# Taking the depthwise 3x3 convolution of the upper 128 channels from TensorE to VectorE

### Which function is being tuned?

```python
xz = x @ w_in.T                          # x: group-normalised, (2, 64, 64, 128); D_INNER = 256
xi, z = jnp.split(xz, 2, axis=-1)
xc = jnp.transpose(xi, (0, 3, 1, 2))     # 256 channels
xc = jax.lax.conv_general_dilated(xc, conv_w, (1, 1), 'SAME', feature_group_count=D_INNER, ...) \
     + conv_b[None, :, None, None]       # depthwise: nine taps to a channel
xc = silu(xc)                            # what the selective scan reads
```

### What was edited?

The low half stays on TensorE with nine diagonal matrices in place of eighteen. The high half's nine taps become a chain on VectorE: one `tensor_scalar` and eight `scalar_tensor_tensor` on 128x512 elements, each waiting for the one before, into one of two `taps` buffers in SBUF, which ScalarE's silu reads. ScalarE takes over both copies into the padded image. TensorE expands two chunks ahead of the convolution in place of one.

```diff
--- before.py
+++ after.py
@@ -160,18 +160,20 @@
     with ExitStack() as ctx:
         p = Place(nc, ctx)
         pad = p.sb(f"xi_pad_b{b}", [P, 2, PAD, PAD])
-        diag = p.sb(f"conv_diag_b{b}", [P, 2, 9, P])
+        diag = p.sb(f"conv_diag_b{b}", [P, 9, P])
         xn = [p.sb(f"cxn_b{b}_{s}", [P, CH]) for s in range(2)]
+        taps = [p.sb(f"taps_b{b}_{s}", [P, ROWS, WW]) for s in range(2)]
         psx = [p.ps(f"psx_b{b}_{s}", [P, 2, CH]) for s in range(2)]
-        psc = [[p.ps(f"psc_b{b}_{half}{s}", [P, CH]) for s in range(2)] for half in range(2)]
+        psc = [p.ps(f"psc_b{b}_{s}", [P, CH]) for s in range(2)]
         pad_zeroed = p.sem("pad_zeroed")
         diag_ready = p.sem("diag_ready")
         xn_ready = p.sem("xn_ready")
         xi_ready = p.sem("xi_ready")
-        low_padded = p.sem("low_padded")
-        high_padded = p.sem("high_padded")
-        conv_ready = [p.sem(f"conv_ready{half}") for half in range(2)]
-        xc_ready = p.sem("xc_ready")
+        padded = p.sem("padded")
+        low_ready = p.sem("low_ready")
+        tap_added = p.sem("tap_added")
+        low_done = p.sem("low_done")
+        high_done = p.sem("high_done")
         with nc.Block() as block:
             @block.gpsimd
             def _(pool):
@@ -187,46 +189,50 @@
 
                 normalize(0)
                 normalize(1)
-                for half in range(2):
-                    for tap in range(9):
-                        dve.tensor_scalar(diag[:, half, tap, :], cm("ident"), wa("conv_w", 9 * half + tap), None,
-                                          ALU.mult).then_inc(diag_ready, 1)
-                dve.wait_ge(pad_zeroed, 1)
+                for tap in range(9):
+                    dve.tensor_scalar(diag[:, tap, :], cm("ident"), wa("conv_w", tap), None, ALU.mult).then_inc(diag_ready, 1)
                 for c in range(CB):
-                    dve.wait_ge(xi_ready, c + 1)
-                    dve.tensor_copy(pad[:, 0, c * ROWS + 1:(c + 1) * ROWS + 1, 1:1 + WW],
-                                    psx[c % 2][:, 0, :].rearrange("p (h w) -> p h w", w=WW)).then_inc(low_padded, 1)
                     if c + 2 < CB:
                         normalize(c + 2)
+                    dve.wait_ge(padded, min(c + 2, CB))
+                    if c >= 2:
+                        dve.wait_ge(high_done, c - 1)
+                    link = Steps(dve, tap_added, 9 * c)
+                    for tap in range(9):
+                        dy, dx = divmod(tap, 3)
+                        some = pad[:, 1, c * ROWS + dy:(c + 1) * ROWS + dy, dx:dx + WW]
+                        if tap == 0:
+                            link(dve.tensor_scalar(taps[c % 2][:, :, :], some, wa("conv_w", 9), None, ALU.mult))
+                        else:
+                            link(dve.scalar_tensor_tensor(taps[c % 2][:, :, :], some, wa("conv_w", 9 + tap),
+                                                          taps[c % 2][:, :, :], ALU.mult, ALU.add))
 
             @block.tensor
             def _(pe):
                 def expand(c):
                     pe.wait_ge(xn_ready, c + 1)
                     if c >= 2:
-                        pe.wait_ge(low_padded, c - 1)
-                        pe.wait_ge(high_padded, c - 1)
+                        pe.wait_ge(padded, c - 1)
                     for half in range(2):
                         mm = pe.matmul(psx[c % 2][:, half, :], wa("win", half * P, P), xn[c % 2][:, :],
                                        start=True, stop=True)
                     mm.then_inc(xi_ready, 1)
 
                 expand(0)
-                pe.wait_ge(diag_ready, 18)
+                expand(1)
+                pe.wait_ge(diag_ready, 9)
                 for c in range(CB):
-                    if c + 1 < CB:
-                        expand(c + 1)
-                    pe.wait_ge(low_padded, min(c + 2, CB))
-                    pe.wait_ge(high_padded, min(c + 2, CB))
-                    for half in range(2):
-                        if c >= 2:
-                            pe.wait_ge(xc_ready, 2 * (c - 2) + half + 1)
-                        for tap in range(9):
-                            dy, dx = divmod(tap, 3)
-                            mm = pe.matmul(psc[half][c % 2][:, :], diag[:, half, tap, :],
-                                           pad[:, half, c * ROWS + dy:(c + 1) * ROWS + dy, dx:dx + WW],
-                                           start=(tap == 0), stop=(tap == 8))
-                        mm.then_inc(conv_ready[half], 1)
+                    if c + 2 < CB:
+                        expand(c + 2)
+                    pe.wait_ge(padded, min(c + 2, CB))
+                    if c >= 2:
+                        pe.wait_ge(low_done, c - 1)
+                    for tap in range(9):
+                        dy, dx = divmod(tap, 3)
+                        mm = pe.matmul(psc[c % 2][:, :], diag[:, tap, :],
+                                       pad[:, 0, c * ROWS + dy:(c + 1) * ROWS + dy, dx:dx + WW],
+                                       start=(tap == 0), stop=(tap == 8))
+                    mm.then_inc(low_ready, 1)
 
             @block.scalar
             def _(act):
@@ -235,17 +241,25 @@
 
                 def put(c):
                     act.wait_ge(xi_ready, c + 1)
-                    act.activation(pad[:, 1, c * ROWS + 1:(c + 1) * ROWS + 1, 1:1 + WW],
-                                   psx[c % 2][:, 1, :].rearrange("p (h w) -> p h w", w=WW), ACT.Copy).then_inc(high_padded, 1)
+                    for half in range(2):
+                        ins = act.activation(pad[:, half, c * ROWS + 1:(c + 1) * ROWS + 1, 1:1 + WW],
+                                             psx[c % 2][:, half, :].rearrange("p (h w) -> p h w", w=WW), ACT.Copy)
+                    ins.then_inc(padded, 1)
+
+                def silu(c):
+                    out = [xc[:, half].rearrange("p h w -> p (h w)")[:, c * CH:(c + 1) * CH] for half in range(2)]
+                    act.wait_ge(low_ready, c + 1)
+                    act.activation(out[0], psc[c % 2][:, :], ACT.Silu, bias=wa("conv_b", 0)).then_inc(low_done, 1)
+                    act.wait_ge(tap_added, 9 * c + 9)
+                    act.activation(out[1], taps[c % 2][:, :, :].rearrange("p h w -> p (h w)"), ACT.Silu,
+                                   bias=wa("conv_b", 1)).then_inc(high_done, 1)
 
                 put(0)
+                put(1)
                 for c in range(CB):
-                    if c + 1 < CB:
-                        put(c + 1)
-                    for half in range(2):
-                        act.wait_ge(conv_ready[half], c + 1)
-                        act.activation(xc[:, half].rearrange("p h w -> p (h w)")[:, c * CH:(c + 1) * CH],
-                                       psc[half][c % 2][:, :], ACT.Silu, bias=wa("conv_b", half)).then_inc(xc_ready, 1)
+                    if c + 2 < CB:
+                        put(c + 2)
+                    silu(c)
 
 
 def selective_scan(nc, b, cm, wa, xproj, dtw, xc, y, bcd):
```

### Where does the old version spend its time?

One profiled execution on the slowest core, in us unless ns is written; L12 is line 12 of the kernel. 1 busy time (PEld: TensorE's weight loads), 2 busy tenths in 40 slices (PEclk: granted clock), 3 DMA queues, 4 the chain that ended last, 5 costly groups with the idle time before them and its releaser, 6 DMA issues. The chain is left out here.

```text
span 9059.5 us, 101563 instructions
## 1 busy us (share of the span) xinstructions
PE 7527.1 (83%) x27968; PEld 3670.6 (41%) x27968; DVE 6771.7 (75%) x8611; ACT 5199.8 (57%) x6470; POOL 3447.1 (38%) x1486
## 2 busy tenths in 40 slices
PE   6989989998889988997649999999666777777767
PEld 2322323223232333322327999998232223323243
DVE  1999999993799999996665665564777777777756
ACT  1555555552455555553334555553788999999931
POOL 0999999991699999993000000000000000000000
PEclk9998999999898999998879999998999988999879
DMA  1232233220232233320012333322000000000000
GB/s 42 101 105 98 98 103 106 101 96 1 81 107 101 97 107 109 103 96 30 0 53 44 53 52 52 52 53 69 1 0 0 1 0 1 0 1 1 1 1 17
DMA packets 223696, 483.29 MB, mean 53 GB/s; under 512 B 21784, under 2 KB 95768, under 8 KB 221600
## 3 DMA queue, kind: packets, MB, share of 16 engines
q1 hardware_dynamic: 223424, 480.13, 18.1%
HBM read 461.17 MB, written 18.87 MB: 53 GB/s over the span
## 5 line engine op out<-in xcount | busy, mean ns | idle before, releaser
L562 DVE TENSOR_TENSOR_SCAN h_b<-ps_da_b,state_b,dbx_b 128x512 f32<-128x512 f32 x2048 | 2501.8, 1273 | 181.7 <-ACT ps_da_b L473 136.5
L598 POOL TENSOR_TENSOR h_b<-h_b,c_all_b 128x1024 f32<-128x1024 f32 x1024 | 2397.2, 2357 | 224.9 <-ACT state_b L460 220.1
L390 PE MATMUL ps_y_b<-h_b,common_sb 128*128 128x512 f32 x4096 | 2198.7, 665 | 270.2 <-POOL h_b L598 255.6
L473 ACT ACTIVATE ps_da_b<-delta_b,neg_a_b 128x512 f32<-128x512 f32 x2048 | 1403.7, 691 | 1428.6 <-DVE h_b L562 1411.8
L390 PEld LDWEIGHTS ps_y_b<-h_b,common_sb 128*128 128x128 f32 x4096 | 764.0, 203 | 1661.4 <-issue 964.7
L1951 DVE TENSOR_SCALAR u_tok<-g_rep,f_bias 128x1024 f32<-128x1024 f32 (+11 forms) x1760 | 1036.1, 657 | 446.5 <-PE ps_s L1921 443.2
L1879 ACT ACTIVATE u_tok<-u_tok 128x4096 f32<-128x4096 f32 (+7 forms) x440 | 1311.0, 3015 | 51.0 <-DVE u_tok L1951 50.2
L1651 DVE TENSOR_TENSOR v_lo<-s_ps_v,v_hi 128x512 fp32r<-128x512 f32 x1024 | 693.1, 692 | 571.4 <-ACT v_hi L1622 568.6
L1921 PE MATMUL ps_s<-u_tok,w 128*32 128x512 f32 (+3 forms) x6336 | 777.6, 613 | 311.2 <-ACT u_tok L1879 308.8
L1622 ACT ACTIVATE v_hi<-s_ps_v 128x512 fp32r<-128x512 f32 x1024 | 614.0, 600 | 658.4 <-PE s_ps_v L1558 600.9
L586 POOL TENSOR_TENSOR dbx_b<-u_b,b_all_b 128x1024 f32<-128x1024 f32 x384 | 906.4, 2360 | 0.2
(11 more groups left out here) (325 smaller groups left out, 9096.7 us busy)
## 6 DMA issues: line engine op xcount, KB each, us to landing
c_all_b<-bc_rows SPq DMA_DIRECT2D x512, 512.0 KB, 3.6
b_all_b<-bc_rows SPq DMA_DIRECT2D x384, 256.0 KB, 3.4
phi_in<-phi_table SPq DMA_DIRECT2D x256, 256.0 KB, 4.9
spectrum<-x_spec SPq DMA_DIRECT2D x32, 256.0 KB, 4.7
spec_in<-spectrum SPq DMA_DIRECT2D x64, 128.0 KB, 2.8
xt<-in_x_cm_dram SPq DMA_DIRECT2D x4, 1024.0 KB, 7.9
bc_rows<-bc_rows_b SPq DMA_DIRECT2D x64, 64.0 KB, 3.2
x_spec<-in_m_plus_dram SPq DMA_DIRECT2D x4, 1024.0 KB, 6.9
```

What stands on the lines that cost most here:

```text
L390: pe.matmul(ps_y[:, half, :], cm("ident"), h[n % HR][:, half, :], start=(n == 0), stop=(n == NS - 1)).then_inc(y_summed, 1)
L473: act.activation(da[half][:, :], delta[s][:, half, :], ACT.Exp, scale=neg_a[:, k, half, n:n + 1]).then_inc(da_ready, 1)
L562: dve.tensor_tensor_scan(h[r][:, half, order], da[half][:, order], dbx[n % NR][:, half, order], state[:, k % 2, half, n:n + 1], ALU.mult, ...
L598: pool.tensor_tensor(h[n % HR][:, :, :], h[n % HR][:, :, :], halves(c_all[n // NQ % NR][:, n % NQ, :], 2), ALU.mult).then_inc(hc_ready, 2)
```

### How fast was the old version?

| | |
|---|---|
| time, median of 3 runs | 9056.14 us (9055.49 to 9061.9) |
| profiled execution: its own time, its span | 9061.33 us, 9059.5 us |
| PE, DVE, ACT, POOL busy over the whole span | 83%, 75%, 57%, 38% |
| convolution matmuls (L226): first and last start | 54.9 us, 2307.2 us (two images) |
| ACT idle before the silu (L247), released by L226 | 241.2 us in 32 waits, both images |

### Did it help?

Change in run time: -1.5%.

| | before | after |
|---|---|---|
| time, median of 4 runs | 9057.96 us (9055.49 to 9061.9) | 8918.97 us (8911.19 to 8921.74) |
| profiled execution's span | 9059.5 us | 8909.4 us |
| `conv_branch`, first image | 156.81 us | 88.07 us |
| `conv_branch`, second image | 156.86 us | 88.03 us |

The ratio is 0.9848, with a 95% interval of 0.9833 to 0.9864: 139 us less by the medians. The two lower rows are read from ScalarE's timeline: the stage's own table load (its first instruction there) to the load that opens the selective scan behind it. They give 68.74 and 68.83 us, together 137.6 us.

A forecast was written before the change was run, and what follows sets the result against it. TensorE's matmuls were taken to bound the stage: 71 us an image against 140.5, about 1 us given back, saving 69 us an image, 138 in all. Forecast 8918 us, range 8900 to 8952 us.

The forecast's parts named there:

- The bound: TensorE bounds the convolution stage; nine taps at 7.8 us plus an expansion at 1.7 us make about 9.5 us a chunk.
- the wait for the padded chunk: TensorE's 0.79 us wait a chunk goes, as expanding two chunks ahead takes the copy off its path.
- The chain: VectorE's eight scalar_tensor_tensor at 0.75 us, links of about 0.04 us, first tap and normalisation: 7.6 us, hidden behind 9.5 us.
- taps of 1.2 us on strided rows: If VectorE's taps took 1.2 us, its 11.4 us would set the period; time about 8950 us.
- The lower clock: TensorE's thinner stream at lower clock: 18.9 us a chunk, about 9065 us; called unlikely (within 0.2% 0.02, slower 0.02).
- The sum: Eight chunks of an image take 71 us against 140.5 us, saving 69 us an image, 138 us in all.
- the second silu and the later start: A second silu at the stage's end and a slightly later start give back about 1 us an image.

### Why was the prediction right?

The main cause, shown: TensorE's matmuls set the time of this stage, and the change takes 18 of 36 recorded convolution matmuls a chunk off it. With these matmuls left out of the kernel before, nothing put in their place and its order kept, the stage was 121.2 us shorter for the two images, out of the 137.6 us that the whole change took off it.

- The bound. The forecast was a period of about 9.5 us in place of 18.22 us, from matmuls that start every 0.43 us. It is 9.44 us, with no idle between PE's lines.
- The second, smaller part. The forecast also took the wait for the padded chunk off the path, by expanding two chunks ahead. With that order alone, and all taps still on TensorE, the stage was 15.6 us shorter for two images and the kernel took 9048.54 us against 9062.27 us. The 0.79 us wait before the taps vanished, and the period fell by 1.05 us: 0.94 us between the start of an expansion and the first tap behind it (1.72 us where it was 2.66 us), and 0.11 us between that tap and the next expansion. The two parts, 121.2 and 15.6 us, add up to 136.8 of the 137.6 us.
- The chain. It was put at 7.6 us a chunk with the normalisation, from the durations of other scalar_tensor_tensor in the kernel and the idle between linked ones. It is 7.27 us: eight instructions of 0.752 us, each with 0.036 us of idle (2.3 us over 64), and about 1 us for the first tap (0.48 us long) and the normalisation. The estimate was 0.3 us too high, which cost nothing, since the chain is hidden. The rows of the same operation on 128x512 elements carried over to rows taken from a padded image. The Trainium skill, "VectorE: DVE Perf Modes", section "The DRAIN you can't avoid", says that a semaphore after each instruction cost nothing extra in its own chain of copies; the 0.036 us here agree that the link is cheap, though no run here chains the taps without it.
- Hidden or not. With one tap of nine left on VectorE the kernel took 8917.63 us, the same as with nine (8918.97 us). With the chain done twice VectorE set a period of 14.09 us, and the kernel took 9002.96 us. So VectorE has about 2.2 us to spare in a chunk with an expansion (9.44 - 7.27), and the forecast's case of taps of 1.2 us on strided rows, which would have set the period, did not arise: they took 0.752 us.
- The lower clock. It was named as the strongest way not to be faster: 22 matmuls at 0.86 us, 18.9 us a chunk. The granted clock was 1.00 in the stretch from 55 to 130 us, and TensorE's matmuls followed each other without idle from the first tap to the last. In the run with the chain done twice there are waits between them, and the clock falls, as the last section shows.
- The sum. 138 us were forecast for the two images; the stage is 137.6 us shorter, and the medians differ by 139 us. The pieces inside it are as close: from the old start of the taps at 54.9 us to the last silu at 126.95 us are 72.05 us, where 71 us and about 1 us for the second silu and the later start had been put. That the forecast time, 8918 us, lies within 1 us of the median is in part luck: the runs of the changed kernel spread over 10.5 us, and the kernel before gave medians of 9057.96 and 9062.27 us in its two sets of runs. The stage's 137.6 us is the better evidence.

What stays open is small. The two profiled executions differ by 12.5 us outside `conv_branch`, where no instruction was changed. 10.2 us of it lie in one later stretch, between the last two table loads on ScalarE: 2269.2 us before, 2259.1 us after. Over six profiled kernels that differ in this stage alone, the span without the stage was 8726.6 us (one tap of nine) and 8733.3 us (the changed kernel) for the two shortest stages, and 8741 to 8746 us for the other four, the kernel before highest with 8745.8 us. So it rises somewhat with the length of the stage, by 19 us in all, where the runs of the kernel before alone spread over 27 us; each value is one execution, and the cause stays open. It is no part of the 137.6 us.

### What carries over to other kernels?

When one engine's stream fills a stage and another engine stands idle there, price the moved work by rows of the same operation and size, and compare the two periods per chunk: the saving is the whole of the work that leaves, as long as the receiver's period (here 7.27 us) stays under the giver's new one (9.44 us). Past that point the receiver's work adds to the time about one for one, as the doubled chain showed: 109 us of work, some 27 us of slack, 81 us more time. An order that looks a step further ahead, so that the copies between the engines leave the path, was a gain of its own here (15.6 of 137.6 us), and a test with the order alone tells the two apart.

### What did the runs show of the hardware that had not been expected?

With the chain done twice, TensorE idled 5.96 us before an expansion, and its four matmuls then took 3.72 us where they took 1.88 us in the changed kernel; after an idle of 2.65 us, one chunk later, they still took 3.50 us. The granted clock by window in that run (the column behind the busy times of PE, PEld, DVE, ACT and POOL):

```profile
64.00:69.00 5.00, 0.00 (x0) 0.00 (x0) 4.79 (x7) 0.43 (x1) 0.00 (x0) 0.74 0.00 0
69.00:73.30 4.30, 3.63 (x5) 1.58 (x6) 4.08 (x8) 0.72 (x1) 0.00 (x0) 0.51 0.00 0
73.30:83.60 10.30, 7.82 (x19) 3.14 (x17) 9.84 (x14) 2.22 (x4) 0.00 (x0) 0.99 0.00 0
```

The clock falls while TensorE stands idle (0.74 is the mean of that stretch), is 0.51, that is 1.2 GHz, over the expansion, and is back at 0.99, 2.4 GHz, for the taps that follow. The Trainium skill, "TensorE: Matmul & The Clock Gate", section "Loop structure matters more than you think", says that long waits between matmuls (its example is a wait for DMA) send the array to its slower level and back-to-back matmuls keep it at the faster; the two kernels agree, with 0.51 behind the wait and 1.00 in the changed kernel's unbroken stream. It cost the period nothing here: VectorE, which set the 14.09 us, waited for a padded chunk only once in each image, ahead of its first chain.
